# Moving ScalarE's copy of a pair's attention output to between the two exponentials of the dense stage

### What is the reference?

```python
def reference(x, Wq, Wk, Wv, Wr, ...):            # x: 4 x 512 x 128, float32
    x = x + dense_attention(layernorm(x))
    x = x + local_blocks(layernorm(x))
    return x

def dense_attention(x):                            # 16 heads of 64
    scores = 0.125 * einsum('bqhd,bkhd->bhqk', q, k) - 50.0 * causal
    attn = softmax(scores)
    return einsum('bhqk,bkhd->bqhd', attn, v).reshape(b, s, 1024) @ Wr

def local_blocks(x):                               # depth 6, window 32
    for i in range(6):
        x = attn_layer(shift_tokens(x), ...) + x   # l2norm, rotary, windows of 32
        x = ffn_layer(shift_tokens(x), ...) + x    # layernorm, gated gelu
    return x
```

### What was edited?

For iterations with `g + 4 >= PAIRS` (from `g = 4` on) the copy into `OT` now stands between `dense_exp(g + 3, 0)` and `dense_exp(g + 3, 1)`. For `g` below 4 it stays behind both. The copy, its two waits and its signal are the same. In iterations 21 to 23 there are no exponentials left.

```diff
+                def keep_out(g):
+                    act.wait_ge(d_values.sem, d_values.at(g))
+                    act.wait_ge(d_y.sem, d_y.at(g - 2))
+                    act.activation(OT[g % 2][:, :], bank[6][:, g % 2 * P:g % 2 * P + P], ACT.Copy).then_inc(d_okept.sem, 1)
+
...
                         act.activation(QT[:, u, :], q_bank(u)[:, 0:FRAME], ACT.Copy).then_inc(d_qkept.sem, 1)
+                    if dense(g) and g + 4 >= PAIRS:
+                        keep_out(g)
                     if dense(g + AHEAD):
                         dense_exp(g + AHEAD, 1)
...
                     if g == STEPS - 1:
                         keep_x(0)
-                    if dense(g):
-                        act.wait_ge(d_values.sem, d_values.at(g))
-                        act.wait_ge(d_y.sem, d_y.at(g - 2))
-                        act.activation(OT[g % 2][:, :], bank[6][:, g % 2 * P:g % 2 * P + P], ACT.Copy).then_inc(d_okept.sem, 1)
+                    if dense(g) and g + 4 < PAIRS:
+                        keep_out(g)
```

### Where does the old version spend its time?

The page is one execution under the profiler, slowest core; times in us unless marked ns, Lnnn a source line. Parts: engine busy times, 40 slices in busy tenths (PEclk is TensorE's granted clock), DMA queues, the critical chain, the costliest instruction groups (busy, mean ns, idle before and its releaser), DMA issues.

```text
span 525.5 us, 13554 instructions; the slowest of 8 cores (521.4 to 525.5 us)
## 1 busy us (share of the span) xinstructions
PE 474.8 (90%) x5059; PEld 342.8 (65%) x5059; DVE 369.2 (70%) x862; ACT 305.1 (58%) x670; POOL 288.9 (55%) x437
## 2 busy tenths in 40 slices
PE   7899999999779999899898898999998998989886
PEld 5366756766557667676676576776766766766656
DVE  2545557657486796897877876978968878779514
ACT  2545655555252855756847658558567576585453
POOL 2322433324586675875856756777657757567300
PEclk9999999999898999999999999999999999999979
DMA  7950000020000020032002120030200300000000
GB/s 214 240 178 2 2 1 2 0 82 2 1 1 1 12 73 1 1 123 82 1 3 77 46 82 3 1 119 4 82 2 0 123 2 1 3 1 2 5 1 11
DMA packets 15299, 20.85 MB, mean 40 GB/s; under 512 B 1408, under 2 KB 11908, under 8 KB 14468
## 3 DMA queue, kind: packets, MB, share of 16 engines
q1 hardware_dynamic: 15236, 20.00, 12.6%
HBM read 19.82 MB, written 0.18 MB: 38 GB/s over the span
## 4 chain that ended last, share of the span: by engine, by line
PE 60%; DVE 19%; issue 7%; POOL 5%; ACT 5%; SPq 2%; DMA 1%; DVEq 0%; POOLq 0%
PE bank L705 13%; PE bank L629 7%; PE bank L673 7%; PE bank L771 5%; PE bank L564 4%; DVE RSL L1119 4%; PE bank L649 4%; DVE T L1089 3%; DVE SS L1097 3%; PE bank L781 3%; ACT PR L922 3%; PE bank L573 3%; PE bank L588 3%; DVE T L1090 2%; PE bank L729 2%
## 5 line engine op out<-in xcount | busy, mean ns | idle before, releaser
L409 POOL TENSOR_TENSOR T<-T 128x512 f32<-128x512 f32 x72 | 91.0, 1273 | 74.8 <-DVE T L1090 73.7
L416 POOL TENSOR_TENSOR T<-T,RN 128x512 f32<-128x512 f32 x72 | 74.3, 1043 | 6.5
L705 PEld LDWEIGHTS bank<-YS,WU 128*128 128x128 f32 x576 | 68.2, 192 | 10.8 <-issue 9.2
L705 PE MATMUL bank<-YS,WU 128*128 128x128 f32 (+1 forms) x576 | 71.3, 278 | 1.4 <-issue 1.4
L629 PE MATMUL bank<-WQK,ZA 128*128 128x512 f32 x144 | 69.8, 607 | 0.2 <-DVE PL L1115 0.2
L467 POOL TENSOR_SCALAR PR<-PR,RI 128x512 f32<-128x512 f32 x48 | 32.6, 693 | 64.0 <-DVE RI L1203 63.8
L1089 DVE TENSOR_TENSOR T<-bank,TABL 128x512 f32<-128x512 f32 x72 | 49.4, 686 | 25.0 <-issue 12.8
L922 ACT ACTIVATE PR<-PR,NM 128x512 f32<-128x512 f32 x48 | 34.3, 715 | 41.5 <-DVE NM L1228 41.5
L891 ACT ACTIVATE SQ<-bank 128x512 f32<-128x512 f32 x72 | 43.0, 597 | 21.0 <-PE bank L629 20.8
L649 PE MATMUL bank<-ident,T 128*128 128x128 f32 x288 | 45.6, 283 | 5.5 <-POOL T L416 5.4
L696 PE MATMUL bank<-PT,XK 64*128 64x512 f32 x132 | 37.4, 645 | 14.3 <-ACT PT L912 13.6
(11 more groups left out here) (118 smaller groups left out, 921.4 us busy)
## 6 DMA issues: line engine op xcount, KB each, us to landing
WQK<-wqk_dram SPq DMA_DIRECT2D x6, 1024.0 KB, 6.5
WVT<-wvt_dram SPq DMA_DIRECT2D x6, 512.0 KB, 4.5
WO<-wo_dram SPq DMA_DIRECT2D x6, 512.0 KB, 5.8
W1S<-w_dram SPq DMA_DIRECT2D x6, 341.0 KB, 7.7
MASK<-mask_dram SPq DMA_DIRECT2D x3, 256.0 KB, 8.4
W2S<-w_dram SPq DMA_DIRECT2D x6, 114.0 KB
WR<-attn_Wr_dram SPq DMA_DIRECT2D x1, 512.0 KB, 10.6
W<-attn_Wk_dram SPq DMA_DIRECT2D x1, 384.0 KB, 6.5
```

The lines of the kernel that those rows point to most:

```text
L409: pool.tensor_tensor(t1, t1, t2[:, :, ::-1, :], ALU.add).then_inc(s_rot.sem, 1)
L416: pool.tensor_tensor(t1, t1, r, ALU.mult).then_inc(s_scaled.sem, 1)
L705: m = pe.matmul(MISC[:, part(t, Y)], WU[l % 2][:, h, :], YS[:, h, part(t)], start=h == 0, stop=h == HEADS - 1)
```

### How long did it take before?

| | value |
|---|---|
| time, median of 3 runs | 529.11 us (529.06 to 530.06) |
| the profiled execution's own time | 527.4 us |
| its span on the slowest core | 525.5 us (cores: 521.4 to 525.5) |
| mean granted TensorE clock of that core | 0.986 |
| PE busy | 474.8 us, 90% |
| DVE busy | 369.2 us, 70% |
| ACT busy | 305.1 us, 58% |
| POOL busy | 288.9 us, 55% |

### Faster or slower?

Run time stayed within half a per cent, down by 0.35%.

The changed kernel takes 526.81 us (median of 20 executions) against 529.06 us for the kernel before (median of 20). The two medians are 2.25 us apart. The ratio over the executions that are compared is not the quotient of the two: it is 0.9965, with a 95% interval of 0.9954 to 0.9976, which is 1.85 us less (0.0035 x 529.06), give or take 0.6 us.

A forecast was written before the change was run, and what follows sets the result against it. Dense iterations with a TensorE gap were bound by a 4.05 us loop through ScalarE, becoming roughly 3.75 us closed by VectorE; 8 x 0.3 = 2.4 us less gave 526.7 us, range 525.6 to 528.4.

The forecast's parts named there:

- two kinds of iteration: Dense stage: gapless TensorE steps of 4.41 us, gaining nothing; the others, loops through ScalarE of 4.05 us, gaining.
- a loop of exponential, exponential, copy, dense_out: Dense stage, 4.05 us closed through ScalarE: dense_out follows the transposes at once, up to 0.46 us less.
- a new loop of 3.75 us: Dense iterations where TensorE waited: roughly 3.75 us, closed by VectorE, 0.3 us less in each of 8, 2.4 us in all.
- Nothing later gives it back: After the dense stage: the local layers follow on the same chain, so the 2.4 us saved stay saved.
- 17 affected iterations: Dense stage: about 9 of the 17 close through ScalarE, one of those held by VectorE's norm work, leaving 8 gaining.
- The rival that was named: Gapless dense iterations: later probability copies stall TensorE 0.2 us in each of 9, no gain elsewhere, 530.9 us; slower: chance 0.06.

### Why the prediction of 526.7 us was right in its sum and wrong in two of its steps

The time measured is 526.81 us where 526.7 us was predicted. Two errors stood against each other: the dense stage gave 4.05 us where 2.4 us were forecast, which is 1.65 us more, and 2.06 us were lost again at the hand-over to the local layers, where the prediction said that nothing would be. 4.05 - 2.06 = 1.99 us is what was left at the first instruction of ScalarE for the local layers, and the ratio of the times says 1.85 us (0.9965, interval 0.9954 to 0.9976). That the sum fits is luck.

**Where the gain is: right.** The prediction had two kinds of iteration, those in which TensorE works without a gap and those in which it stood still for the copy, and a gain only in the second kind. The first maxima of units 3 to 10 and of units 15 to 21 (a unit is one pair of heads of one tile of rows, and one iteration brings one unit's maximum) kept their distances within 0.01 us. With the copy moved only in eight iterations of the second kind, and the order of before kept in the rest, the kernel took 0.992 of the time before (0.990 to 0.994). In a ninth TensorE had stood 0.45 us for the copy as well, but VectorE's work on the norm held the maximum; it gained next to nothing, as said: 4.11 us against 4.14.

**Why it is there: right.** The prediction had a loop of exponential, exponential, copy, dense_out (TensorE's product of the copied tile `OT` with `WR`), scores, maximum, and dense_out could start earlier in it. In the kernel before, dense_out stood 0.45 us behind the transposes for the copy; in the changed kernel it followed them at once, and steps of 4.05 us became steps of 3.34 to 3.65 us. With the early copy in place and dense_out alone made to wait for the second exponential, the steps were 4.11 us and the ratio to the kernel before 0.9995 (0.9972 to 1.0017). The early start of dense_out is the main cause of the faster time.

**How large it is: mis-sized.** The prediction had a new loop of 3.75 us, closed by VectorE, and so 0.3 us less in each of eight. VectorE closes it at 3.34 to 3.35 us in the first and the last step of the run of five. In the three between, TensorE closes it at 3.61 to 3.65 us, with no gap from its product with the values on: in two of them it does extra work for the norm, and in the other that product had waited 0.24 us for VectorE's addition. The steps behind the last three moved copies went from 4.05 to 3.60, from 4.05 to 3.39 and, from the last maximum to the first projection, from 2.79 to 2.49 us. In all, the eight gave 4.05 us, half a microsecond each on average. The sum took durations where the spacing of starts counts. An instruction on ScalarE or VectorE starts before the one ahead of it has ended in the profile:

- the copy into OT has a row of 0.26 us, but the exponential behind it started 0.16 us after it (79.92 to 80.08), so the second exponential came 0.16 and not 0.26 us later;
- VectorE's copy of 0.69 us was followed by the addition 0.60 us after its start (81.00 to 81.60), and the addition of 0.28 us by the maximum after 0.21 us (81.60 to 81.81).

From the first exponential to the next maximum that makes 1.80 + 0.60 + 0.21 = 2.61 us, where the prediction had 2.95 to 3.0. The three overlaps are 0.10, 0.09 and 0.07 us; the rest is time between the addition and the maximum for which it had no row, and rounding (its own starts of the maximum, 0.32 to 0.37 us earlier, became 0.3). These spacings could be read to within 0.03 us in the timeline of before: ScalarE's next copy started 0.16 us after the copy into OT (78.09 to 78.25), VectorE's addition 0.61 us after its copy (87.31 to 87.92), and the maximum 0.24 us after the addition (87.92 to 88.16). The Trainium skill, on the page "ScalarE: Activation LUTs", section "What ACT_TABLE_LOAD costs", states that back-to-back ACTIVATEs overlap by about 93 ns. The trace of the changed kernel agrees: 0.26 - 0.16 = 0.10 us.

**"Nothing later gives it back": wrong.** The prediction counted 17 affected iterations, those that have exponentials, and took 21 to 23 as untouched. The condition moves the copy there too, ahead of the two squares (ScalarE's first work for the local layers). The copy waits for the product with the values, which TensorE does only behind the two projections, and ScalarE did nothing past the copy meanwhile: it stood idle for 2.38 us. So the first square came 3.12 us behind the first projection instead of 1.06, and VectorE and GpSimd behind it were later too: GpSimd's first sum of rotated parts had 1.99 us left of the 4.05. With only this part of the change the first square came 2.06 us later than before; with the copy early only as long as there are exponentials, the first square came 1.06 us behind the projection again and the whole 4.05 us reached it. In time, the changed kernel took 527.5 us beside 525.48 us for the kernel with eight early copies and the old order at the end (medians of four and five executions on one chip, with no overlap between the two).

**The rival that was named** was a stall of TensorE by the later copies of probabilities in gapless iterations. It didn't occur: with the copy into OT early in all the nine iterations with exponentials other than the eight (the gapless ones and the one held by the norm), and with it late in all of them, unit 3 to unit 23 took 89.33 and 89.32 us.

### What carries over to other kernels?

When an instruction that waits for another engine is moved up in an in-order queue, list for every iteration what it now stands ahead of, the drain of the loop included: a guard that fits the steady state can pick up other work at the end, and here that cost 2.06 of 4.05 us. Price a loop by the distances between starts in the timeline, not by adding the durations of rows, which overlap: 0.07 to 0.10 us on each of three instructions made most of the difference between the 3.75 us forecast and the 3.35 us that a step took. A move pays only where the engine behind it stood waiting, and not even everywhere there: TensorE had nine waits for the copy, one of them was hidden behind VectorE's work on the norm, and the other eight of twenty moved copies made the whole gain.

### What did the runs show of the hardware?

From the first maximum of unit 3 to that of unit 23 the dense stage repeats itself to 0.04 us on all eight cores and in every run in which these iterations have the same order, while what comes some 20 us behind it does not. In windows of 4 us on core 0 of the kernel before (busy time and number of instructions of PE, PEld, DVE, ACT, POOL, then the granted TensorE clock, the DMA share and GB/s), and in the middle one of them on core 0 of the changed kernel:

```profile
134.00:138.00 4.00, 1.78 (x16) 1.59 (x15) 0.77 (x3) 1.57 (x5) 3.44 (x8) 1.00 0.00 0
138.00:142.00 4.00, 3.53 (x11) 2.30 (x12) 0.69 (x1) 0.60 (x1) 1.41 (x2) 0.57 0.00 0
142.00:146.00 4.00, 4.00 (x105) 2.71 (x104) 3.12 (x6) 1.20 (x2) 1.75 (x2) 1.00 0.02 4
...
138.00:142.00 4.00, 3.76 (x58) 2.19 (x58) 2.14 (x4) 1.79 (x3) 0.34 (x2) 1.00 0.00 0
```

In the kernel before TensorE had stood 2.68 us waiting for GpSimd, and in the window after it the granted clock was 0.57, a mix of the two levels of 1.2 and 2.4 GHz. In the changed kernel it had stood 2.69 us at the same place, and the clock was 1.00. The four projections of the next tile, just behind that wait, took 2.64 us in the first case and 1.88 in the second:

```profile
140.38 2.64 PE L629 MATMUL bank<-WQK,ZA 128*128 128x512 f32 x4
...
138.73 1.88 PE L629 MATMUL bank<-WQK,ZA 128*128 128x512 f32 x4
```

It is no mark of either kernel: core 2 of the kernel before had 1.00 in that window, and core 4 of the changed kernel 0.71. The first product of queries and keys of the local layers (L673) came 115.5 to 117.9 us behind unit 3 on the cores of before, and 113.9 to 115.6 us on those of the changed kernel. In each kernel the earliest is the core that had 1.00 in that window; whether the clock makes up all of the scatter is not shown. For a change of 2 us a scatter of this size on single cores is as large as the effect, and marks within the stage decide sooner.
